# A four-layer graph network in one kernel: constants loaded later on another queue, and the last chunk in four quarters

## The chip, the cores and the metric

The kernel runs on one core of a Trainium2 chip. The metric is the device time in microseconds of one launch, as a median of several runs. The engines are TensorE (PE, with PEld for its weight loads), VectorE (DVE), ScalarE (ACT), GpSimd (POOL) and SyncE (SP). SP and ACT also issue DMAs from their own queues, and POOL can.

## The reference

`x` is 4096x128 and `adj` is 4096x4096, both float32. Four layers follow one another, each with a residual and a layer norm over 128 features (weights are 128x128, or 128x256 for W):

```python
# layer 0 (DEGREE)
inv_deg = 1.0 / (sum(adj, axis=1) + beta)
x = layernorm(x + inv_deg[:, None] * (adj @ x + beta[:, None] * x) @ kernel + bias)
# layer 1 (CONCAT)
x = layernorm(x + maximum(concat([x, adj @ x], -1) @ W.T + b, 0))
# layer 2 (BATCHNORM)
h = adj @ (x @ W) + b
h = gamma * (h - mean(h, 0)) * rsqrt(var(h, 0) + EPS) + beta
x = layernorm(x + where(h >= 0, h, 0.2 * h))
# layer 3 (SAGE)
deg = clip(sum(adj, axis=1, keepdims=True), 1.0)
x = layernorm(x + x @ W_self + (adj @ x / deg) @ W_neigh)
```

## The kernel before

Everything stays in float32. The work is the product of `adj` with 128 features, four times. A layer has 8 chunks of 512 rows of `adj` (numbered 0 to 7), and a chunk has two slabs of 4 MB, 512 rows by 2048 columns. So there are 64 slabs, and slab i belongs to chunk i // 2 of the whole program. The slabs go through the ring `raw` with three places: slab i can be loaded only when slab i - 3 has been turned by DVE and, in the DEGREE layer, also folded by POOL (`free_slab`). SP's queue loads quadrants 0 and 1 of each slab (32 partitions each), ACT's queue quadrants 2 and 3. Slabs 0 to 4 are loaded in two halves of columns, eight DMAs of 512 KB in all; later ones in four of 1 MB. Slabs 0 and 1 come with `x`.

DVE turns the slab in 32x32 squares (`turn`, L580): each call turns two blocks of 128 columns for all 512 rows into one place of the ring `turned`, which has 8 places. PE then makes two matmuls on it (`multiply`, L782), with 128x128 of features as weights and 512 columns moving, into the PSUM tile `agg`. In the trace each such float32 matmul is two records. A chunk is 16 such pairs, n = 0 to 15, so 64 records. DVE can be at most eight pairs ahead of PE.

The rest of chunk c's work is done inside chunk c + 1. `copy_agg` on ACT (L395) brings the sum into `agg_t`, with its columns put in another order; `weights` on PE (L850, called behind pair 1, `WEIGHTS_AT`) makes four matmuls of 128x128 into `y`; then DVE runs `epilogue` in four parts: combine with the residual (L630), statistics (L638), variances (L644, L646), and after the root on ACT (L402) the factors (L652 to L666). ACT normalizes (`normalize`, L408), and SP stores. `EPILOGUE_AT = (10, 11, 12, 14)` says behind which `turn` a part comes. For chunk 0 of the first layer the parts come behind (14, 15, 15, 15), and `weights` behind pair 6.

In the DEGREE layer the row sums of `adj` are made as well: POOL adds the two halves of the columns of four groups at a time (`fold_slab`, L330, four folds for each slab), and ACT sums each fold with 16 activations a slab (`sum_rows`, L365). A fold may overwrite an earlier one only when ACT has summed that. PE gathers the sums (`degrees`, L829, called at the head of `weights`), ACT copies them (`copy_degrees`, L379) and DVE inverts them (`invert`, L597 to L600) ahead of combine.

The order on each engine is the order in which the code calls these functions. Constants (weights, biases) are loaded by SP behind slab 1 (`load_constants`, L280 to L288). The last chunk of the program, chunk 7 of SAGE, has nothing behind it: when its 16 pairs are done, ACT copies the whole `agg`, PE makes `y`, DVE runs all four parts, ACT normalizes, and SP issues four stores (L277).

Of the kernel before, what the change touches and what calls it, by code (L numbers as in the profile page):

```python
# [16 lines left out]
SLABS = 2  # L17
# [8 lines left out]
SLAB_COUNT = LAYERS * CHUNKS * SLABS  # L26
LOAD = 16 * QUADRANTS
LOOPS = 16 * SLABS
CONSTANTS = 16 * 10
# [6 lines left out]
FIRST_WEIGHTS_AT, FIRST_EPILOGUE_AT = 6, (14, 15, 15, 15)  # L36
# [23 lines left out]
def gnn_layers(nc, x, adj, w_degree, bias_degree, self_loop, w_concat, bias_concat, w_batch, bias_batch,  # L60
# [4 lines left out]
    adj_slabs = adj.rearrange("(a g s r) (t q f) -> a s t q r g f", a=SLABS, g=GROUPS, r=QUAD, t=SLABS, q=QUADRANTS)  # L65
    x_by_half = x.rearrange("(a q h i j) d -> a h q j i d", a=SLABS, q=QUADRANTS, h=2, j=QUAD)
# [3 lines left out]
    with ExitStack() as ctx:  # L70
# [116 lines left out]
        loops_loaded, constants_loaded = sem("loops_loaded"), sem("constants_loaded")  # L187
# [18 lines left out]
        first_var, first_std, first_norm, first_normed = sem("first_var"), sem("first_std"), sem("first_norm"), sem("first_normed")  # L206
        leaky_done, residual_added, rows_flipped = sem("leaky_done"), sem("residual_added"), sem("rows_flipped")
# [32 lines left out]

        def load_slab(engine, i, quadrants):
            k, t = divmod(i, SLABS)
            a, s = divmod(k % CHUNKS, BLOCK_SET)
            part = slab_part(k, t)
            if i <= HALVED:
                for h in range(2):
                    half = slice(HALF * h, HALF * (h + 1))
                    loaded = slab_loaded[i % RAW_RING] if h else half_loaded[i]
                    for q in quadrants:
                        engine.dma_start(raw[lanes(q), i % RAW_RING, :, half], adj_slabs[a, s, part, q][:, :, half],  # L250
                                         ).then_inc(loaded, 16)
                    if k == 0:
                        load_x(engine, part, h, quadrants)
            else:
                for q in quadrants:
                    engine.dma_start(raw[lanes(q), i % RAW_RING, :, :], adj_slabs[a, s, part, q],
                                     ).then_inc(slab_loaded[i % RAW_RING], 16)

        def load_x(engine, a, h, quadrants):
            for q in quadrants:  # L260
                engine.dma_start(x_rows[lanes(q), a, h], x_by_half[a, h, q]).then_inc(x_loaded[a][h], 16)  # L261

# [3 lines left out]
        def whole_slab(engine, i):  # L266
            if i <= HALVED:
                half_slab(engine, i)
            engine.wait_ge(slab_loaded[i % RAW_RING], LOAD * (i // RAW_RING + 1))

        @block.sync
        def _(sp):
# [6 lines left out]
            def load_constants():  # L279
                sp.dma_start(w0[:, :], w_degree).then_inc(constants_loaded, 16)  # L280
                sp.dma_start(bias0[:, 0, :], bias_degree.partition_broadcast(P)).then_inc(constants_loaded, 16)
                sp.dma_start(w1, w_concat).then_inc(constants_loaded, 16)
                sp.dma_start(bias1[:, 0, :], bias_concat.partition_broadcast(P)).then_inc(constants_loaded, 16)
                sp.dma_start(w2[:, :], w_batch).then_inc(constants_loaded, 16)
                sp.dma_start(w3_self[:, :], w_self).then_inc(constants_loaded, 16)
                sp.dma_start(w3_neighbour[:, :], w_neighbour).then_inc(constants_loaded, 16)
                for to, a in ((bias2, bias_batch), (gamma2, gamma), (beta2, shift_batch)):
                    sp.dma_start(to[:, :], a.rearrange("(p a) -> p a", a=1)).then_inc(constants_loaded, 16)  # L288

            for i in range(SLAB_COUNT):  # L290
# [3 lines left out]
                if i == 1:  # L294
                    load_constants()
                if i % SLABS == 0 and i >= SLABS * (CHUNKS * SAGE + 3):
                    store(i // SLABS - CHUNKS * SAGE - 3)
            for c in range(CHUNKS - 3, CHUNKS):
# [652 lines left out]
```

## Time and profile before

| | before |
|---|---|
| median of 3 runs | 1004.58 us (1001.38 to 1004.82) |
| profiled execution, its own time | 1001.08 us |
| span of the profiled execution | 999.3 us |
| PE busy | 950.5 us, 95% of the span |
| DVE busy | 753.4 us, 75% |
| ACT, POOL busy | 219.2 us, 172.5 us |
| DMA | 273.69 MB at a mean of 274 GB/s |

The span is from the first to the last instruction of the trace; 1.8 us of the execution's own time lie outside it. PE is busy nearly throughout, so what can be changed are its gaps, at the start, between layers and at the end, and the number and length of its instructions. A busy share over the whole span does not tell which wait ends last in the first 130 us or behind the last chunk; that is read from the rows below.

### The profile page before, as it was taken

The numbers are of one execution on the slowest core, as the hardware profiler recorded it, in microseconds if no ns is written. First come the engines' busy times: TensorE is split into PE (matmuls) and PEld (weight loads), VectorE is DVE, ScalarE is ACT, GpSimd is POOL, SyncE is SP. The second block draws the span as 40 slices with busy tenths as digits, with TensorE's granted clock in tenths as the row PEclk, the third lists the DMA queues.
The fourth block names the chain that finished last, engine by engine and source line by source line (L and its number), as shares of the span: only waits on it lengthen the run. The fifth ranks groups of instructions, "written<-read, shape, count | busy, mean of one in ns | idle before, by whom it ended". The sixth has DMA issues, their size and how long they took to land.

```text
span 999.3 us, 7929 instructions
## 1 busy us (share of the span) xinstructions
PE 950.5 (95%) x2566; PEld 448.9 (45%) x2566; DVE 753.4 (75%) x1140; ACT 219.2 (22%) x807; POOL 172.5 (17%) x94
## 2 busy tenths in 40 slices
PE   3969999999999999999999999999979999999995
PEld 1324344444444555454554444444434444444442
DVE  1668799998977766777667777777778977787771
ACT  0354456655511101111011000000015111111101
POOL 1566577666400000000000000000003000000000
PEclk9979999999999999999999999999988999999998
DMA  8999999999999898988988999999965799999800
GB/s 228 277 341 292 317 320 303 289 298 309 289 331 280 270 292 263 278 251 270 293 260 278 310 285 307 307 309 312 303 222 169 245 328 321 323 292 292 280 0 21
DMA packets 156233, 273.69 MB, mean 274 GB/s; under 512 B 5761, under 2 KB 35361, under 8 KB 156193
## 3 DMA queue, kind: packets, MB, share of 16 engines
q1 hardware_dynamic: 81088, 137.90, 46.4%
q10 hardware_dynamic: 75040, 135.28, 43.1%
q8 instruction: 20, 0.33, 0.1%
q14 instruction: 21, 0.16, 0.1%
q0 software_dynamic: 64, 0.02, 0.0%
HBM read 271.07 MB, written 2.10 MB: 273 GB/s over the span
## 4 chain that ended last, share of the span: by engine, by line
PE 85%; SPq 6%; DMA 4%; DVE 3%; ACT 1%; issue 1%; ACTq 0%; DVEq 0%
PE agg L782 80%; DMA raw<-in_adj 4%; SPq L250 3%; PE y L850 2%; SPq L261 1%; DVE turned L580 1%; PE y_own L866 1%; PE y L848 1%; PE y_own L817 1%; ACT projected L365 1%; PE rows_turned L858 0%; PE own_turned L805 0%; ACT odd L408 0%; PE sums L829 0%; SPq L288 0%
## 5 line engine op out<-in xcount | busy, mean ns | idle before, releaser
L580 DVE STREAM_TRANSPOSE turned<-raw 128x1024 f32<-128x1024 f32 x512 | 622.3, 1234 | 199.2 <-PE agg L782 162.2
L782 PE MATMUL agg<-turned,odd 128*128 128x512 f32 x1024 | 449.9, 595 | 1.2 <-ACT odd L451 1.1
L782 PEld LDWEIGHTS agg<-turned,odd 128*128 128x128 f32 x1024 | 191.8, 191 | 226.3 <-issue 219.3
L782 PE MATMUL agg<-turned,even 128*128 128x512 f32 x512 | 228.5, 605 | 17.1 <-DVE turned L580 9.4
L782 PE MATMUL agg<-turned,projected 128*128 128x512 f32 x512 | 220.6, 592 | 0.0
L330 POOL TENSOR_TENSOR projected<-raw 128x1024 f32<-128x1024 f32 x64 | 149.0, 2363 | 96.8 <-ACT projected L365 58.0
L782 PEld LDWEIGHTS agg<-turned,even 128*128 128x128 f32 x512 | 98.2, 194 | 140.9 <-issue 113.3
L782 PEld LDWEIGHTS agg<-turned,projected 128*128 128x128 f32 x512 | 97.0, 190 | 120.5 <-issue 120.3
L365 ACT ACTIVATE projected<-projected 128x256 f32<-128x256 f32 x256 | 102.4, 401 | 16.2 <-issue 14.3
L353 POOL TENSOR_TENSOR even<-even,normed_t 128x512 f32<-128x512 f32 x7 | 8.9, 1268 | 498.5 <-ACT normed_t L438 498.5
L402 ACT ACTIVATE std<-var_eps 128x4 f32<-128x4 f32 x31 | 6.4, 205 | 217.6 <-DVE var_eps L646 217.2
L365 ACT ACTIVATION_READ_ACCUMULATOR projected<-projected 128x1 f32 x256 | 47.8, 187 | 0.0
L388 ACT ACTIVATE odd<-agg 128x512 f32<-128x512 f32 x8 | 4.8, 597 | 193.5 <-DVE bn_stats L612 193.5
L408 ACT ACTIVATE even<-new,minus_mean,rstd 128x128 f32<-128x128 f32 x64 | 26.4, 482 | 44.7 <-DVE minus_mean L666 44.7
L425 ACT ACTIVATE own_rows<-y_own,self_rstd 128x128 f32<-128x128 f32 x32 | 9.1, 368 | 76.5 <-PE y_own L817 73.5
L395 ACT ACTIVATE agg_t<-agg 128x512 f32<-128x512 f32 x24 | 14.3, 595 | 41.2 <-PE agg L782 41.0
L408 ACT ACTIVATE odd<-new,minus_mean,rstd 128x128 f32<-128x128 f32 x32 | 13.2, 482 | 35.2 <-DVE minus_mean L666 35.2
L638 DVE BATCH_NORM_STATS2 stats<-new 128x6 f32<-128x128 f32 x96 | 20.0, 270 | 0.0
L630 DVE SCALAR_TENSOR_TENSOR new<-y,inv_degree,own_rows 128x128 f32<-128x128 f32 x32 | 8.7, 335 | 14.8 <-PE y L850 14.8
L379 ACT ACTIVATE row_degrees<-sums 32x4 f32<-32x4 f32 x32 | 5.3, 164 | 37.1 <-issue 23.2
L653 DVE SCALAR_TENSOR_TENSOR newton<-rstd,var_eps 128x4 f32<-128x4 f32 x24 | 11.9, 496 | 0.8
L850 PE MATMUL y<-w_t,agg_t 128*128 128x128 f32 x64 | 12.4, 275 | 0.0
(94 smaller groups left out, 297.8 us busy)
## 6 DMA issues: line engine op xcount, KB each, us to landing
raw<-in_adj ACTq DMA_DIRECT2D x118, 1024.0 KB, 15.3
raw<-in_adj SPq DMA_DIRECT2D x118, 1024.0 KB, 13.8
raw<-in_adj SPq DMA_DIRECT2D x20, 512.0 KB, 15.8
raw<-in_adj ACTq DMA_DIRECT2D x20, 512.0 KB, 15.3
out<-even SPq DMA_DIRECT2D x32, 64.0 KB, 13.9
even<-in_x SPq DMA_DIRECT2D x8, 128.0 KB, 12.9
even<-in_x ACTq DMA_DIRECT2D x8, 128.0 KB, 13.8
normed_t<-in_L_gnn_W SPq DMA_DIRECT2D x1, 128.0 KB, 8.9
```

The lines of the kernel that those rows point to most:

```text
L250: engine.dma_start(raw[lanes(q), i % RAW_RING, :, half], adj_slabs[a, s, part, q][:, :, half],).then_inc(loaded, 16)
L261: engine.dma_start(x_rows[lanes(q), a, h], x_by_half[a, h, q]).then_inc(x_loaded[a][h], 16)
L330: nc.gpsimd.tensor_tensor(folds[:, f], raw[:, i % RAW_RING, groups, 0:HALF], raw[:, i % RAW_RING, groups, HALF:WIDTH], ALU.add).then_inc(r ...
L365: done = nc.scalar.activation(folds[:, f, g, :], folds[:, f, g, :], ACT.Copy, accum_out=row_parts[:, c % 2, t, at:at + 1])
L395: nc.scalar.activation(agg_t[:, :].rearrange("p (b q j) -> p b q j", b=BLOCK_SET, q=QUADRANTS), agg[:, e % 2, :].rearrange("p (q b j) -> p ...
L408: done = nc.scalar.activation(output_of(layer)[:, BLOCK_SET * c + b, :], unnormed(layer, c, b), ACT.Identity, scale=scale_of(layer, c)[:, ...
L580: done = nc.vector.transpose(turned[:, p % TURNED_RING].rearrange("p b (g r) -> p g b r", g=GROUPS), squares)
L638: last = nc.vector.bn_stats(stats[:, e % 2, b, :], unnormed(layer, c, b))
L653: step(nc.vector.scalar_tensor_tensor(out=scratch, in0=first, scalar=-0.5, in1=square, op0=ALU.mult, op1=ALU.mult))
L782: last = nc.tensor.matmul(agg[:, k % 2, :], operand, turned[:, p % TURNED_RING, b, :], start=n == 0 and b == 0, stop=n == PAIRS - 1 and b ...
L817: last = nc.tensor.matmul(y_own[:, columns(b)], even_t[:, c, columns(b)], w3_self[:, :], start=True, stop=True)
L850: last = nc.tensor.matmul(y[:, columns(b)], agg_t[:, columns(b)], by, start=layer != CONCAT, stop=True)
```

## The change

Three parts.

1. The constants no longer go through SP's queue. `w0` and `bias0`, which the first chunk needs, are issued by POOL behind its folds of slab 0, and the others by POOL behind chunks 2, 3 and 4 of the DEGREE layer.
2. ACT's order at the start is another one. The DMAs of its half of slabs 2 and 3 stand one by one behind each group of four activations of `sum_rows`, and `copy_agg` of the first chunk comes ahead of its issues of slab 4, the fifth slab. In later chunks of the DEGREE layer `copy_agg` and `sum_rows` of the chunk's first slab stand ahead of the load; `degrees` is called on PE behind pair 4 (pair 6 for the first chunk) and no longer ahead of `weights`, `weights` of the first chunk comes behind pair 1, and the four parts of the epilogue come behind pairs (12, 13, 14, 15). The turning of `w1` moves from chunk 1 to chunk 6.
3. The last chunk is done in four quarters of 128 rows. A quarter takes four steps of eight blocks with 128 columns moving, so four times as many matmuls of a quarter of the length. Behind each quarter follow its own copy, one `weights` matmul, its own epilogue and its own stores. The stores of the last quarter are shared by SP and ACT. The two slabs of this chunk are loaded with four times as many DMAs, each of 256 KB.

```diff
+LAST = LAYERS * CHUNKS - 1
+QUARTERS, QUARTER_STEPS, STEP_BLOCKS = 4, 4, 8
-FIRST_WEIGHTS_AT, FIRST_EPILOGUE_AT = 6, (14, 15, 15, 15)
+DEGREE_EPILOGUE_AT = (12, 13, 14, 15)
+FIRST_EPILOGUE_AT = (14, 15, 15, 15)
+FIRST_DEGREES_AT, DEGREES_AT = 6, 4
...
+            def copy_quarter(b):
+                act.wait_ge(pair_used, PAIRS * LAST + QUARTER_STEPS * (b + 1))
+                act.wait_ge(y_done, y_count(SAGE, CHUNKS - 2))
+                nc.scalar.activation(agg_t[:, columns(b)], quarter_sums(b), ACT.Copy).then_inc(quarter_copied, 1)
...
-            load(2)
-            sum_rows(0, 0)
-            load(3)
-            sum_rows(0, 1)
-            load(4)
-
+            sum_rows(0, 0, loading=2)
+            sum_rows(0, 1, loading=3)
             for c in range(1, CHUNKS):
+                copy_agg(DEGREE, c - 1)
                 if c == 1:
-                    sum_rows(c, 0)
-                copy_agg(DEGREE, c - 1)
+                    load(RAW_RING + 1)
+                sum_rows(c, 0)
                 load(SLABS * c + 3)
                 copy_degrees(c - 1)
...
+            copy_agg(SAGE, CHUNKS - 2)
+            copy_own_rows(CHUNKS - 1)
+            copy_quarter(0)
+            root(SAGE, CHUNKS - 2)
+            normalize(SAGE, CHUNKS - 2)
+            copy_quarter(1)
+            normalize_quarter(0)
+            copy_quarter(2)
+            normalize_quarter(1)
+            normalize_quarter(2)
+            copy_quarter(3)
+            normalize_quarter(3)
+            store_quarter(act, QUARTERS - 1, range(2, QUADRANTS))
...
+            def finish_quarter(b):
+                to, one, at = new[:, 1, b, :], slice(b, b + 1), BLOCK_SET * (CHUNKS - 1) + b
+                if b == 0:
+                    free_new(LAST)
+                    dve.wait_ge(own_rows_copied, CHUNKS)
+                dve.wait_ge(quarter_done, b + 1)
+                step(nc.vector.scalar_tensor_tensor(out=to, in0=quarter_rows(b), scalar=inv_degree[:, at:at + 1],
+                                                    in1=own_rows[:, b, :], op0=ALU.mult, op1=ALU.add))
...
+            def last_chunk():
+                for n in range(PAIRS):
+                    multiply_quarter(n)
+                    if n == WEIGHTS_AT:
+                        weights(SAGE, CHUNKS - 2)
+                    if n == 2:
+                        own_products(CHUNKS - 1)
+                    b, behind = divmod(n, QUARTER_STEPS)
+                    if b and behind == 0:
+                        weights_quarter(b - 1)
+                weights_quarter(QUARTERS - 1)
```

The change shows in the order of the instructions at three places. The first is SP's queue at the start, from its last issues of `x`, those of slab 1, on. Before, with `w`, `bias` and the like as the constants:

```order
L261 DMA even<-in_x 32x8x128 x2
L280 DMA w<-in_L_gnn_kernel 128x128
L281 DMA bias<-in_L_gnn_bias 128x128
L282 DMA normed_t<-in_L_gnn_W 128x256
L283 DMA bias<-in_L_gnn_b 128x128
L284 DMA w<-in_L_gnn_W 128x128
L285 DMA w_self<-in_L_gnn_W_self 128x128
L286 DMA w_neighbour<-in_L_gnn_W_neigh 128x128
L288 DMA bias<-in_L_gnn_b 128x1
L288 DMA gamma<-in_L_gnn_gamma 128x1
L288 DMA beta<-in_L_gnn_beta 128x1
L250 DMA raw<-in_adj 32x16x256 x12
```

After:

```order
L284 DMA even<-in_x 32x8x128 x2
L260 DMA raw<-in_adj 32x16x256 x12
L279 DMA raw<-in_adj 32x16x512 x100
L325 DMA out<-even 32x4x128 x4
L279 DMA raw<-in_adj 32x16x512 x4
```

Ten issues have left SP's queue, and the twelve of slabs 2, 3 and 4 stand directly behind slab 1.

The second is ACT at the same time, from its last `x` on: `projected,row_parts<-projected` are the activations of `sum_rows`, `agg_t<-agg` is `copy_agg`, `row_degrees<-sums` is `copy_degrees`. Before:

```order
L261 DMA even<-in_x 32x8x128 x2
L250 DMA raw<-in_adj 32x16x256 x4
L365 ACT_TABLE_LOAD
L365 ACTIVATE projected,row_parts<-projected 128x256 x16
L250 DMA raw<-in_adj 32x16x256 x4
L365 ACTIVATE projected,row_parts<-projected 128x256 x16
L250 DMA raw<-in_adj 32x16x256 x4
L365 ACTIVATE projected,row_parts<-projected 128x256 x16
L395 ACTIVATE agg_t<-agg 128x512
L256 DMA raw<-in_adj 32x16x512 x2
L379 ACTIVATE row_degrees<-sums 32x4 x4
```

After, from the fifth fold (the first of slab 1) on; ahead of it the four folds of slab 0 and the four DMAs of slab 2 alternate in the same way:

```order
L420 ACTIVATE projected,row_parts<-projected 128x256 x4
L260 DMA raw<-in_adj 32x16x256
L420 ACTIVATE projected,row_parts<-projected 128x256 x4
L260 DMA raw<-in_adj 32x16x256
L420 ACTIVATE projected,row_parts<-projected 128x256 x4
L260 DMA raw<-in_adj 32x16x256
L420 ACTIVATE projected,row_parts<-projected 128x256 x4
L260 DMA raw<-in_adj 32x16x256
L454 ACTIVATE agg_t<-agg 128x512
L260 DMA raw<-in_adj 32x16x256 x4
L420 ACTIVATE projected,row_parts<-projected 128x256 x16
L279 DMA raw<-in_adj 32x16x512 x2
```

Loads and sums alternate, `agg_t<-agg` has gone ahead of slab 4's four DMAs, and `row_degrees<-sums` (the next row) still stands behind the sums of slab 2 and the loads of slab 5.

The third is PE in the last chunk: `agg<-turned,odd` are the matmuls with `adj`, `y<-w_neighbour,agg_t` those of `weights`, `y_own` the residual's product. Before, from the `weights` of chunk 5 on:

```order
L850 MATMUL y<-w_neighbour,agg_t 128x128 x4
L782 MATMUL agg<-turned,odd 128x512 x26
L817 MATMUL y_own<-w_self,even 128x128 x4
L782 MATMUL agg<-turned,odd 128x512 x6
L850 MATMUL y<-w_neighbour,agg_t 128x128 x4
L782 MATMUL agg<-turned,odd 128x512 x26
L817 MATMUL y_own<-w_self,even 128x128 x4
L782 MATMUL agg<-turned,odd 128x512 x2
L850 MATMUL y<-w_neighbour,agg_t 128x128 x4
```

After, from the `weights` of chunk 6 (behind pair 1 of the last chunk) on:

```order
L978 MATMUL y<-w_neighbour,agg_t 128x128 x4
L879 MATMUL agg<-turned,odd 128x128 x8
L947 MATMUL y_own<-w_self,even 128x128 x4
L879 MATMUL agg<-turned,odd 128x128 x16
L887 MATMUL y<-w_neighbour,agg_t 128x128
L879 MATMUL agg<-turned,odd 128x128 x32
L887 MATMUL own_turned<-w_neighbour,agg_t 128x128
L879 MATMUL agg<-turned,odd 128x128 x32
L887 MATMUL rows_turned<-w_neighbour,agg_t 128x128
L879 MATMUL agg<-turned,odd 128x128 x24
L887 MATMUL rows_turned<-w_neighbour,agg_t 128x128
```

The 128-wide `weights` matmuls of the quarters stand between the steps, and only one is left behind the last step.

## Rows read from the trace of the kernel before

**Rows 1.** The page's busy time of each engine.

```profile
PE 950.5 (95%) x2566; PEld 448.9 (45%) x2566; DVE 753.4 (75%) x1140; ACT 219.2 (22%) x807; POOL 172.5 (17%) x94
```

**Rows 2.** PE's timeline, first chunks: start, us, group, idle before.

```profile
59.59 14.96 PE L782 MATMUL agg<-turned,even 128*128 128x512 f32 x28 [8.02 <-DVE turned L580]
...
98.37 15.62 PE L782 MATMUL agg<-turned,even 128*128 128x512 f32 x36
...
131.47 8.75 PE L782 MATMUL agg<-turned,even 128*128 128x512 f32 x20
```

**Rows 3.** SP's queue, timeline 30 to 80 us.

```profile
31.61 1.07 SPq L280 DMA_DIRECT2D w<-in_L_gnn_kernel  x1
...
40.46 34.74 SPq L250 DMA_DIRECT2D raw<-in_adj  x12
```

**Rows 4.** DMA in the first 100 us, 40 slices of 2.5 us.

```profile
GB/s 48 143 126 232 196 232 330 336 310 325 337 320 282 293 340 300 269 223 183 229 289 334 347 349 349 348 348 351 348 347 333 249 303 305 313 303 220 202 340 358
```

**Rows 5.** DVE's timeline in the first chunks.

```profile
41.81 1.25 DVE L580 STREAM_TRANSPOSE turned<-raw 128x1024 f32<-128x1024 f32 x1 [3.08 <-issue]
...
58.29 2.37 DVE L580 STREAM_TRANSPOSE turned<-raw 128x1024 f32<-128x1024 f32 x2 [11.19 <-DMA raw<-in_adj]
...
79.74 1.31 DVE L597 TENSOR_TENSOR degree<-row_degrees,loop_rows 128x4 f32<-128x4 f32 x1
...
81.18 2.18 DVE L599 TENSOR_SCALAR clipped<-row_degrees 128x4 f32<-128x4 f32 x1
...
83.61 1.13 DVE L630 SCALAR_TENSOR_TENSOR new<-y,inv_looped,biased 128x128 f32<-128x128 f32 x4
...
105.80 3.50 DVE L580 STREAM_TRANSPOSE turned<-raw 128x1024 f32<-128x1024 f32 x3 [5.91 <-DMA raw<-in_adj]
...
136.92 0.14 DVE L599 TENSOR_SCALAR clipped<-row_degrees 128x4 f32<-128x4 f32 x1
```

**Rows 6.** POOL's timeline, folds of slab 3.

```profile
76.36 9.29 POOL L330 TENSOR_TENSOR projected<-raw 128x1024 f32<-128x1024 f32 x4 [2.65 <-issue]
```

**Rows 7.** ACT and its queue, timeline.

```profile
32.35 9.68 ACTq L250 DMA_DIRECT2D raw<-in_adj  x4
...
75.83 0.68 ACT L379 ACTIVATE row_degrees<-sums 32x4 f32<-32x4 f32 x4
...
90.21 0.40 ACT L365 ACTIVATE projected<-projected 128x256 f32<-128x256 f32 x1
...
96.72 0.60 ACT L395 ACTIVATE agg_t<-agg 128x512 f32<-128x512 f32 x1
```

**Rows 8.** Windows: stretch, busy of PE, PEld, DVE, ACT, POOL; PE's granted clock.

```profile
55.00:59.50 4.50, 0.00 (x0) 0.00 (x0) 1.21 (x2) 3.80 (x19) 0.74 (x1) 0.50 1.10 348
...
744.40:755.00 10.60, 8.61 (x19) 4.41 (x20) 8.82 (x47) 5.51 (x14) 3.80 (x3) 0.52 0.26 83
```

**Rows 9.** The chain that ended last, chunks 6 and 7 of SAGE.

```profile
962.98 22.32 PE agg L782 x52
985.30 0.89 PE y_own L817 x8
```

**Rows 10.** The weight loads of one group, by form: busy, mean ns.

```profile
L817 PEld LDWEIGHTS y_own<-w_self,even 128*128 128x128 f32 x64 | 8.4, 192 | 3.8 <-issue 3.8
```

**Rows 11.** Timeline, chunk 6's normalize and the tail behind chunk 7.

```profile
973.92 1.65 ACT L408 ACTIVATE even<-new,minus_mean,rstd 128x128 f32<-128x128 f32 x4 [2.91 <-DVE minus_mean L666]
...
987.94 0.60 ACT L395 ACTIVATE agg_t<-agg 128x512 f32<-128x512 f32 x1 [0.57 <-PE agg L782]
...
989.86 1.12 DVE L630 SCALAR_TENSOR_TENSOR new<-y,inv_degree,own_rows 128x128 f32<-128x128 f32 x4 [14.82 <-PE y L850]
991.02 0.87 DVE L638 BATCH_NORM_STATS2 stats<-new 128x6 f32<-128x128 f32 x4
...
993.78 1.65 ACT L408 ACTIVATE even<-new,minus_mean,rstd 128x128 f32<-128x128 f32 x4 [1.03 <-DVE minus_mean L666]
995.45 1.76 SPq L277 DMA_DIRECT2D out<-even  x4
```

More of the change, by code:

```diff
@@ L543, in _ @@
             load(SLABS * CHUNKS * SAGE + 4)
-            for c in range(CHUNKS):
+            for c in range(CHUNKS - 1):
                 if c > 0:
@@ L708, in chunk @@
                     turn(layer, c, n)
-                    behind = FIRST_EPILOGUE_AT if layer == DEGREE and c == 1 else EPILOGUE_AT
+                    behind = EPILOGUE_AT
+                    if last_layer == DEGREE:
+                        behind = DEGREE_EPILOGUE_AT if last_c else FIRST_EPILOGUE_AT
                     for part, at in enumerate(behind):
@@ L754, in _, with multiply_quarter, weights_quarter @@
                 chunk(SAGE, c, SAGE, c - 1)
-            for part in range(len(EPILOGUE_AT)):
-                epilogue(SAGE, CHUNKS - 1, part)
+            for b in range(QUARTERS):
+                finish_quarter(b)
         @block.tensor
         def _(pe):
+            def multiply_quarter(n):
+                p = PAIRS * LAST + n
+                b, _, _, places = quarter_of(n)
+                u = n % QUARTER_STEPS
+                pe.wait_ge(pair_turned, p + 1)
+                if u == 0 and b > 1:
+                    pe.wait_ge(quarter_copied, b - 1)
+                for m, at in enumerate(places):
+                    last = nc.tensor.matmul(quarter_sums(b), odd[:, at, :], step_blocks(p)[:, m, :],
+                                            start=u == 0 and m == 0, stop=u == QUARTER_STEPS - 1 and m == STEP_BLOCKS - 1)
+                last.then_inc(pair_used, 1)
+            def weights_quarter(b):
+                pe.wait_ge(quarter_copied, b + 1)
+                if b == 0:
+                    pe.wait_ge(y_read, y_count(SAGE, CHUNKS - 2))
+                nc.tensor.matmul(quarter_rows(b), agg_t[:, columns(b)], w3_neighbour[:, :], start=True, stop=True,
+                                 ).then_inc(quarter_done, 1)
             def multiply(layer, c, n):
@@ L835, in weights @@
                     return
-                if layer == DEGREE:
-                    degrees(c)
                 n = y_count(layer, c)
@@ L893, in chunk @@
                     multiply(layer, c, n)
-                    if layer == DEGREE and c == 1 and n == 7:
+                    if layer == DEGREE and c == CHUNKS - 2 and n == 7:
                         turn_w1()
-                    if last_c is not None and n == (FIRST_WEIGHTS_AT if layer == DEGREE and c == 1 else WEIGHTS_AT):
+                    if last_c is not None and n == WEIGHTS_AT:
                         weights(last_layer, last_c)
+                    if last_layer == DEGREE and n == (DEGREES_AT if last_c else FIRST_DEGREES_AT):
+                        degrees(last_c)
                     if last_layer == CONCAT and n == 10:
```

139 lines of the change are left out of this document (101 added, 38 removed).

## The prediction

> **What bounds the kernel now.** I read the page's busy times first: PE is busy for 95% of the span [rows 1], so only its gaps and the length of its work count. PE's timeline gives the gaps. Between chunk 0 and chunk 1 PE sits idle for 8.02 us, until DVE has turned the first pairs of slab 2, so chunk 0 ended at 59.59 - 8.02 = 51.57; chunk 2's third pair starts at 98.37 and chunk 3's third pair at 131.47 [rows 2]. In the middle of the program a chunk is 64 records at 22.32 / 52 = 0.429 us, 27.5 us in all, and the four `weights` matmuls are 8 records at 0.89 / 8 = 0.111 [rows 9], 0.9 us. With that and some 0.4 for the sums, a DEGREE chunk takes 28.8 us when PE never waits. From 98.37 to 131.47 it took 33.1, so 4.3 us are waits too.
>
> Next, who is late. DVE waited 11.19 us for slab 2, to 58.29, and 5.91 us for slab 5, to 105.80 [rows 5]. The DMA slices show why: from 55 to 75 us both queues are full and give 347 to 351 GB/s, but from 37.5 to 50 they give 300, 269, 223, 183 and 229, and from 87.5 to 92.5 only 220 and 202 [rows 4]. SP's queue was on the constants from 31.61 to 40.46, and only then issued slabs 2 to 4, twelve DMAs in 34.74 us, 2.9 us each [rows 3]. That pace is the DMA's: twelve halves of 512 KB with ACT's twelve beside them are 12.6 MB, at 347 GB/s 36 us. An issue is held back until the queue has room. SP thus never made up for its 8.9 us, and slab 5's half on it came when ACT's queue had run dry.
>
> At the other end the path is serial: agg copy from 987.94, combine at 989.86, statistics at 991.02, normalize at 993.78, stores from 995.45 [rows 11], end at 999.3. PE's last pair ended at 987.9, so the tail is 11.4 us.
>
> **The start, step by step.** Without constants SP's twelve issues run from 31.61 to 31.61 + 34.74 = 66.4, 8.9 us earlier. ACT began its own at 32.35 [rows 7]; the sums between them run on the engine while its queue drains, so I take the same pace, to 67.1. Slab 2's first half was issued by SP from 40.46 and turned from 58.29; 8.9 us earlier is 49.4, ahead of chunk 0's end. So PE starts chunk 1 at 51.6, not 59.59, and has no cause to lose its clock there: the clock was granted at 0.50 in the window from 55 to 59.5, behind that idle time [rows 8], and the 28 records from 59.59 took 14.96 us instead of 12.0 [rows 2]. Chunk 1 could so be 11 us earlier.
>
> It will not stay so, because the next in line is ACT and DVE. Behind slab 4's issues ACT sums slab 2: 16 activations of 0.40 us, 6.4 us [rows 7], to 73.5, then `copy_degrees`, 0.7, to 74.2; before, it was done at 75.83 + 0.68 = 76.5. DVE, which before came to `invert` only at 79.74 [rows 5] behind slab 3's turns, now has slab 3 early and waits for ACT there. Invert starts at 74.3, 5.4 us earlier. Before, invert and combine took from 79.74 to 83.61 + 1.13 = 84.74, 5.0 us [rows 5], while POOL folded slab 3 (76.36 to 85.65) [rows 6]; POOL is bound to the same ACT sums and folds slab 3 at about 69 to 78, so I keep the 5.0: combine ends at 79.3. From there the steps are the same: factors, normalize, slab 3's sums from 90.21, agg copy at 96.72 [rows 7], `weights`, third pair at 98.37 [rows 2], 13.6 us behind combine. That gives 92.9, a gain of 5.4 us. PE meanwhile runs out of allowed work: pair 15 of chunk 1 ends at about 82.2, the first turn of chunk 2 is there at 79.3 + 5.0 = 84.3 (a turn, three parts of the epilogue and a turn lie behind combine), pairs 0 and 1 end at 87.9, and `weights` can start at 91.9. That is a new idle time of 4 us on PE.
>
> In chunk 2 both queues are level, so slab 5 comes at about 91 (27.3 MB at 347 GB/s, counted from the 7.3 MB of the first twelve slices [rows 4]: 30 + 58, plus some 2 to land). DVE needs it at 92, not 105.8, and the 4.3 us of waits go: 92.9 + 28.8 = 121.7 against 131.47. **The start gives 9.7 us**, the 5.4 and the 4.3. The row sums of chunk 2 and its agg copy end at about 118.6 and are needed at 120; a late DVE by over 1 us eats into that. From chunk 3 on PE sets the pace before and after.
>
> On invert: `clipped`, 128x4, took 2.18 us while POOL folded and 0.14 when POOL was idle [rows 5]. The Trainium skill, "SBUF — State Buffer", shared port pair, says that DVE and GpSimd lock one port pair for a whole instruction and the loser waits; the trace agrees. Were POOL idle at that point, the sum would be some 3 us better.
>
> The late constants cost nothing in this sum. POOL issues two of them behind its folds of slab 0, at about 35. By SP's first constant (1.07 us [rows 3]) an issue is 1 to 2 us, and POOL has nothing else to do until slab 1 is there, at 41.81 [rows 5]. Even if they land 15 us later, at 52, `w0` is not needed before pair 1 of chunk 1 ends, at 55. Without that cover PE would stand by the difference. The other eight have over 100 us. The `weights` and `degrees` calls moved on PE keep their length; the sum of a fold that now stands behind a DMA issue is at worst one issue late, 2.9 us, and POOL's next fold waits for it. The loads of later chunks stand behind 6.4 us of sums on ACT; a slab has a whole chunk of lead, so I take nothing for that.
>
> **The last chunk.** PE: 128 matmuls of 128 columns are 256 records. No row shows a long run of these; the nearest are eight at 0.111 us, which gives 28.4 us against 27.5, +0.9. The lower bound is 0.107 (a quarter of 0.429), no loss; the upper is the weight load's own 192 ns [rows 10], if loads do not hide behind so short a matmul: 49 us. I take 0.111, since in that very group the loads of 192 ns overlapped. Three quarter `weights` of 0.22 inside add 0.7. One wait is new: chunk 6's normalize takes 1.65 us and ended at 975.57 [rows 11], 16.9 us into the chunk. With the residual's product (0.9) now behind pair 2 and the slower pairs, DVE's turn 14 and factors come about 1.3 us later, and the copy of quarter 1 stands behind that normalize on ACT, to 18.8; PE asks for it at 18.1. So +0.7 there. PE's last step ends 2.3 us later than before.
>
> The tail: copy 0.35 for 0.60; `weights` 0.5 for 1.3 (988.54 to 989.86); combine 0.34 for 1.12; statistics 0.28 for 0.87; aggregates 0.2 for 0.4; the seven small instructions stay 1.5; normalize 0.49 for 1.65; two issues for four, 0.9 for 1.76; the last write's 2.1 us stays. That is -0.25 - 0.8 - 0.8 - 0.6 - 0.2 - 1.15 - 0.9 = -4.7 us. Other quarters' work must be off DVE and ACT by then: a quarter's chain is 2.5 to 3 us and a quarter of PE's work 7. The eight DMAs a slab for each queue instead of two cost 2.6 us of issue on SP, and the slab was issued a chunk ahead. **The end gives 2.4 us**, between 4 and nothing, save for the upper bound.
>
> Together 12 us: 1001.08 - 12.1 = 989.0 against the profiled execution. That one is 3.5 us under the median of the runs, 1004.58; I add half of it, 990.7.
>
> The Trainium skill, "TensorE: Matmul & The Clock Gate", back-to-back issue gap, has a rule that speaks against quarters: in a stream of loads and matmuls at 128 columns the load sets the pace too, 81 ns against 56 alone. By that factor, as an estimate, the last chunk would be 12 us longer. The eight records at 0.111 us do not show it.
>
> **Rivals.** (a) The new 4 us of idle lowers PE's clock. For it: behind the 8 us of idle, and again between the last two layers, the clock was granted at about half, there for some 10 us (744.40 to 755.00 at 0.52) [rows 8]; a loss of 5 us: 996. Against it: the new gap is half of the 8 us, and two pairs run in front of it. (b) The start gains only ACT's 2.3 us, since sums, folds and loads now hold each other up (a fold waits for sums that wait for a DMA issue), and a wait at chunk 3 stays: 1001.1 - 2.3 - 2.4 + 1.8 = 998. (c) ACT's queue is quicker or POOL is out of DVE's way, so there's no gap at chunk 2: 3 to 4 us more, 987. (d) No change: the early slabs only lengthen the wait at the sums, and the tail's gain is eaten by the slower matmuls: 1003. (e) Slower: the weight loads do not hide in a long run of 128 columns. At 192 ns a record PE needs 49 us, 20.7 more than I take: 1011. It decides from 0.111 + 12.1 / 256 = 0.158 us a record.
>
> **How the numbers follow.** Forecast 0.50, (a) 0.20, (b) 0.11, (c) 0.09, (d) 0.05, (e) 0.05. The time is the forecast's, 991. The range takes in (a), (b) and (c): 985 to 999, leaving (d), (e) and the edges. The forecast's own range is 988 to 994. A measurement tells 0.5%, 5 us, from no change; below 999.6 is faster: the forecast, (a), (c) and most of (b), 0.88. Same: (d) and the rest of (b), 0.07. Slower: 0.05.
>
> **What the profile after would show.** No constants on SP's queue, and DMA at over 330 GB/s from 37 to 75 us. PE's idle time at 51.6 gone, one of 3 to 5 us at about 88, in front of `weights`. The third pair of chunk 2 at 93 and of chunk 3 at 122. Invert at 74 to 75, waiting for ACT. Last chunk: records at 0.11 us with PE at full clock, a wait below 1 us behind pair 8, and 6.7 us from the last record to the end. I'm wrong if the queues dry up again, if slab 5 is still awaited, or if the quarter's matmuls go by 0.19.

## The result, and the profile after

| | before | after |
|---|---|---|
| median of 4 runs each, side by side | 1004.25 us | 993.87 us |
| profiled execution | 1001.08 us | 993.62 us |
| its span | 999.3 us | 991.8 us |
| busy PE | 950.5 us | 951.9 us |

The ratio is 0.9901, with a 95% interval of 0.9876 to 0.9925: some 10 us faster, within the range and 3 us behind the forecast. The two spans differ by 7.5 us, the two medians by 10.4; as the predicted sum does, the account below goes by the spans. The other 2.9 us are not accounted for by any trace here: the profiled execution of before, 1001.08 us, is faster than all four of its runs in the table (1001.38 to 1004.82). Ratios are of fast runs; in e2 below one execution of ten, at 1015.21 us, was slow and is in the median but not in the ratio.

PE's timeline of the changed kernel, first chunks, in the columns of [rows 2]:

```profile
42.70 10.97 PE L912 MATMUL agg<-turned,even 128*128 128x512 f32 x24 [1.02 <-DMA even<-in_x]
...
55.05 8.75 PE L912 MATMUL agg<-turned,even 128*128 128x512 f32 x20
63.64 0.51 PE L959 MATMUL sums<-row_parts,fold 128*128 128x16 f32 x4
64.00 13.98 PE L912 MATMUL agg<-turned,even 128*128 128x512 f32 x32
82.80 8.46 PE L912 MATMUL agg<-turned,even 128*128 128x512 f32 x12 [4.82 <-DVE turned L671]
94.11 1.16 PE L978 MATMUL y<-w,agg_t 128*128 128x128 f32 x8 [2.85 <-ACT agg_t L454]
95.10 7.01 PE L912 MATMUL agg<-turned,even 128*128 128x512 f32 x12
101.95 0.51 PE L959 MATMUL sums<-row_parts,fold 128*128 128x16 f32 x4
102.32 22.56 PE L912 MATMUL agg<-turned,even 128*128 128x512 f32 x52
...
125.61 1.88 PE L912 MATMUL agg<-turned,even 128*128 128x512 f32 x4
```

The 8.02 us of idle time at 51.6 [rows 2] are gone. In their place PE waits twice: 4.82 us ahead of pair 15 of chunk 1, and 2.85 ahead of its `weights`. Behind the first wait twelve records take 8.46 us, behind the second 7.01, where twelve at 0.429 take 5.15. The windows (columns of [rows 8]; the last three are PE's granted clock, the DMA's share and GB/s) show the clock there:

```profile
82.80:91.26 8.46, 8.46 (x12) 3.05 (x12) 7.95 (x21) 6.08 (x27) 2.47 (x3) 0.66 1.06 327
95.10:102.10 7.00, 7.00 (x17) 3.02 (x15) 5.39 (x5) 5.34 (x28) 7.00 (x4) 0.76 1.06 319
102.30:124.50 22.20, 22.20 (x54) 9.98 (x54) 21.78 (x37) 10.75 (x49) 14.43 (x10) 1.00 1.05 293
```

Chunk 3's third pair starts at 125.61 and its sums, which now stand behind that pair, are still to come (0.36 us); before, they were done at 131.47. Like for like the start gained 131.47 - 125.61 - 0.36 = 5.5 us. At the start of the last chunk, where the last pair of chunk 6 ends, 4.9 of it are left (953.80 against 958.67). The 0.6 us between are lost late in the DEGREE layer: `weights` follow one another by 28.8 us up to chunk 6, as before, and then by 29.0 and 29.1. The turning of `w1`, two records that the change moved from chunk 1 to chunk 6, is 0.2 us of it.

SP's queue has no constants, and the DMA's first 100 us (slices of 2.5 us, as [rows 4]) no trough from 37.5 to 50. There is one later, 275 and 172 GB/s from 62.5 to 67.5, and 260 and 283 from 75 to 80; what makes them was not tested:

```profile
30.26 37.27 SPq L260 DMA_DIRECT2D raw<-in_adj  x12
```

```profile
GB/s 50 136 128 239 226 277 330 339 320 319 341 322 315 337 326 294 325 348 350 347 347 347 347 351 349 275 172 328 363 345 260 283 342 344 303 333 339 361 369 316
```

DVE's timeline from `invert` and its wait for slab 5, POOL's folds beside it, and ACT with its queue:

```profile
76.03 1.77 DVE L688 TENSOR_TENSOR degree<-row_degrees,loop_rows 128x4 f32<-128x4 f32 x1 [3.28 <-ACT row_degrees L438]
77.83 0.18 DVE L689 RECIPROCAL inv_looped<-degree 128x4 f32<-128x4 f32 x1
77.93 2.17 DVE L690 TENSOR_SCALAR clipped<-row_degrees 128x4 f32<-128x4 f32 x1
80.13 0.18 DVE L691 RECIPROCAL inv_degree<-clipped 128x4 f32<-128x4 f32 x1
80.34 1.12 DVE L721 SCALAR_TENSOR_TENSOR new<-y,inv_looped,biased 128x128 f32<-128x128 f32 x4
...
96.32 3.50 DVE L671 STREAM_TRANSPOSE turned<-raw 128x1024 f32<-128x1024 f32 x3 [0.58 <-DMA raw<-in_adj]
```

```profile
70.79 9.28 POOL L367 TENSOR_TENSOR projected<-raw 128x1024 f32<-128x1024 f32 x4 [6.74 <-ACT projected L420]
```

```profile
64.42 4.44 ACTq L260 DMA_DIRECT2D raw<-in_adj  x1
...
75.32 0.68 ACT L438 ACTIVATE row_degrees<-sums 32x4 f32<-32x4 f32 x4
...
93.46 0.60 ACT L454 ACTIVATE agg_t<-agg 128x512 f32<-128x512 f32 x1
```

The four folds take 2.32 us each and end at 73.1, 75.4, 77.75 and 80.07. `degree` ends at 77.80 and `clipped` at 80.10: each lasts until the fold beside it is over. The same reading fits before: folds that end at 81.0 and 83.3 [rows 6], `degree` that ends at 81.05 and `clipped` at 83.36 [rows 5]. Slab 5 was awaited by DVE for 0.58 us, where before it was 5.91; PE did not stand for it.

The timeline of the last chunk and the tail:

```profile
970.48 1.65 ACT L467 ACTIVATE even<-new,minus_mean,rstd 128x128 f32<-128x128 f32 x4 [3.66 <-DVE minus_mean L757]
...
972.34 0.49 PE L887 MATMUL own_turned<-w_neighbour,agg_t 128*128 128x128 f32 x2 [0.45 <-ACT agg_t L491]
...
972.66 7.31 PE L879 MATMUL agg<-turned,odd 128*128 128x128 f32 x64
...
985.59 0.28 ACT L491 ACTIVATE agg_t<-agg 128x128 f32<-128x128 f32 x1 [2.46 <-PE agg L879]
985.92 0.49 PE L887 MATMUL rows_turned<-w_neighbour,agg_t 128*128 128x128 f32 x2 [0.37 <-ACT agg_t L491]
986.45 0.35 DVE L795 SCALAR_TENSOR_TENSOR new<-rows_turned,inv_degree,own_rows 128x128 f32<-128x128 f32 x1 [3.85 <-PE rows_turned L887]
...
988.85 0.49 ACT L497 ACTIVATE even<-new,minus_mean,rstd 128x128 f32<-128x128 f32 x1 [1.07 <-DVE minus_mean L804]
989.37 0.85 ACTq L316 DMA_DIRECT2D out<-even  x2
```

From the last records' end, 985.57, to the end of the span are 6.2 us. With its tail the last chunk takes 38.0 us, against 999.3 - 958.67 = 40.6 before: the end gains 2.6 us.

### The profile page after: what moved, and what is told of

Same layout as the page of the kernel before. It is cut to its first block, busy times and chain, and to the rows that moved or that the text cites. A ratio compares the mean times of both kernels' runs of the same rounds, so it can differ in the third digit from the quotient of the medians.

```text
span 991.8 us, 8382 instructions
## 1 busy us (share of the span) xinstructions
PE 951.9 (96%) x2758; PEld 465.0 (47%) x2758; DVE 757.7 (76%) x1158; ACT 219.4 (22%) x813; POOL 177.7 (18%) x104
## 4 chain that ended last, share of the span: by engine, by line
PE 86%; ACTq 5%; DVE 4%; ACT 4%; DMA 1%; issue 1%; DVEq 0%
PE agg L912 77%; ACTq L260 3%; PE agg L879 3%; ACT projected L420 2%; PE y L978 2%; ACTq L284 1%; DMA raw<-in_adj 1%; DVE turned L671 1%; PE y_own L994 1%; PE y_own L947 1%; PE y L976 1%; ACT odd L467 1%; DVE clipped L690 0%; DVE degree L688 0%; PE own_turned L935 0%
## 5 line engine op out<-in xcount | busy, mean ns | idle before, releaser
L912 PE MATMUL agg<-turned,odd 128*128 128x512 f32 x960 | 421.8, 594 | 2.1 <-ACT odd L522 1.1
L912 PEld LDWEIGHTS agg<-turned,odd 128*128 128x128 f32 x960 | 179.3, 191 | 212.2 <-issue 204.1
L912 PE MATMUL agg<-turned,even 128*128 128x512 f32 x512 | 231.4, 610 | 10.9 <-DMA even<-in_x 5.9
L879 PE MATMUL agg<-turned,odd 128*128 128x128 f32 x256 | 29.6, 275 | 0.0
L879 PEld LDWEIGHTS agg<-turned,odd 128*128 128x128 f32 x256 | 29.1, 192 | 0.5 <-issue 0.5
L690 DVE TENSOR_SCALAR clipped<-row_degrees 128x4 f32<-128x4 f32 x8 | 15.4, 1924 | 0.0
```

The costliest lines, as they stand in the source:

```text
L690: step(nc.vector.tensor_scalar(clipped[:, :], row_degrees[:, :], 1.0, None, ALU.max))
L879: last = nc.tensor.matmul(quarter_sums(b), odd[:, at, :], step_blocks(p)[:, m, :], start=u == 0 and m == 0, stop=u == QUARTER_STEPS - 1 an ...
L912: last = nc.tensor.matmul(agg[:, k % 2, :], operand, turned[:, p % TURNED_RING, b, :], start=n == 0 and b == 0, stop=n == PAIRS - 1 and b ...
```

## The experiments

The theory: the start fell short because ACT was late with the degrees and with the aggregation's copy, so that PE waited twice. The rivals: PE's clock costs the difference; or the shortfall sits in the constants or in the data. Spans below are those of the profiled executions (before 999.3, changed 991.8); the ratios are against runs of before on the same chip. Two kernels with the same start, e5 and e8, reach chunk 1's `weights` 0.7 us apart, and the intervals of e5 to e9 and e12 overlap with the changed kernel's. What an edit of 1 to 3 us did is therefore read from the places of single instructions in the traces, and the times alone do not show it.

### One part at a time: e1_start_only, e2_last_chunk_only, e3_constants_only, e4_order_only

e1 puts the last chunk back as before, e2 keeps only the quarters. e3 and e4 have the old last chunk too: e3 the late constants with the old order of steps on ACT, PE and DVE, e4 the new order with the constants back on SP. In e1 (and e3, e4):

```diff
-                if k == LAST:
-                    turn_for_quarter(n)
-                    return
...
-            for c in range(1, CHUNKS - 1):
+            for c in range(1, CHUNKS):
                 chunk(SAGE, c, SAGE, c - 1)
-            last_chunk()
+            weights(SAGE, CHUNKS - 1)
```

in e3 besides:

```diff
-            sum_rows(0, 0, loading=2)
-            sum_rows(0, 1, loading=3)
+            load(2)
+            sum_rows(0, 0)
+            load(3)
+            sum_rows(0, 1)
+            load(4)
...
             for c in range(1, CHUNKS):
+                if c == 1:
+                    sum_rows(c, 0)
                 copy_agg(DEGREE, c - 1)
-                if c == 1:
-                    load(RAW_RING + 1)
-                sum_rows(c, 0)
```

and in e4:

```diff
                 load_slab(sp, i, (0, 1))
+                if i == 1:
+                    load_constants()
```

> The changed start (constants on POOL's queue, ACT's new order) with the last chunk as it was. If the two parts add up as the traces say, this gives 4.9 us: chunk 7 of the last layer starts at 953.8 in place of 958.7, and the ratio is 0.995. Rival, the parts depend on each other (the last chunk's quarters hide or cost something in the start): anything else than 0.9945 to 0.9955, with the difference missing in the other half.

> The last chunk in quarters, with the start as it was. If the parts add up: the last chunk with its tail takes 38.0 us in place of 40.6, ratio 0.9974, and the start shows the 8.0 us of idle time again. Rival: the slabs of the last chunk in four times as many DMAs cost time as well, then less than 2.6 us.

> Only the constants are moved to POOL's queue; ACT's order at the start is as before, except that w1 is turned in chunk 6, since it comes later. Theory: the delay of SP's queue was the cause of both waits for slabs, so this alone gives most of the start's gain, 4 to 5 us: ratio 0.9955. Rival: without the loads taken apart between the sums ACT stays late and slab 2 or the row sums set the pace as before; then 0 to 2 us, and the idle time ahead of chunk 1 stays over 3 us.

> Only ACT's and PE's new order at the start; the constants stay on SP's queue. Theory: SP's half of slab 2 still comes 8.9 us late, so PE idles ahead of chunk 1 for about 8 us and slab 5 is late as before; the ratio is 0.998 to 1.002. Rival: the order alone brings the gain (the agg copy ahead of slab 4, sums without a block of loads), then 0.996 or less.

| run | median us | ratio, 95% interval | span us | to before's |
|---|---|---|---|---|
| e1_start_only | 996.21 | 0.9916 [0.9889, 0.9943] | 994.5 | -4.8 |
| e2_last_chunk_only | 1000.49 | 0.9974 [0.9937, 1.0011] | 997.1 | -2.2 |
| e3_constants_only | 998.19 | 0.9946 [0.9921, 0.9971] | 996.3 | -3.0 |
| e4_order_only | 1006.32 | 1.0019 [0.9987, 1.0051] | 1003.5 | +4.2 |

By the spans start and end add up: 4.8 + 2.2 = 7.0 of the 7.5 us, and e2's last chunk again takes 38.0 us. Within the start the parts do not add. The constants alone free PE ahead of chunk 1, but with the old order ACT's agg copy stands behind loads and sums, and PE's wait only moves (e3's PE timeline):

```profile
76.91 2.08 PE L969 MATMUL y<-w,agg_t 128*128 128x128 f32 x8 [14.22 <-ACT agg_t L453]
```

Even so they gain 3.0 us by the span, less than the theory's 4 to 5 and more than the rival's 2. The new order alone brings the copy forward, but the data are late as before, and the waits at `weights` come on top (e4's):

```profile
59.60 6.39 PE L907 MATMUL agg<-turned,even 128*128 128x512 f32 x8 [6.12 <-DVE turned L666]
...
97.46 1.16 PE L973 MATMUL y<-w,agg_t 128*128 128x128 f32 x8 [2.67 <-ACT agg_t L462]
...
131.50 2.08 PE L973 MATMUL y<-w,agg_t 128*128 128x128 f32 x8 [3.82 <-ACT agg_t L462]
```

By the spans the sum of the two is +1.2 us, together they give -4.8: the constants are worth 3 us by themselves, and the new order is worth something only with them. e2's and e4's medians don't tell those two kernels from before, so that e4 is slower is seen in its one trace alone. The constants on SP's queue also go with scatter: the 30 executions of before on that chip spread over 12.5 us, those of e1 over 2.4 and of e3 over 1.8. Why was not tested, and later kernels without them spread by up to 6.1 us on other chips.

### Is it the clock? e6_filled

Five matmuls that nobody reads fill PE's wait ahead of pair 15, so that only short pauses are left there.

```diff
                     multiply(layer, c, n)
+                    if layer == DEGREE and c == 1 and n == 14:
+                        for _ in range(5):
+                            nc.tensor.matmul(y_own[:, :], ident[:, :], even[:, 0:BLOCK_SET, :]...)
```

> The changed kernel with five 512-column matmuls (4.3 us) that nobody reads, on PE ahead of pair 15 of chunk 1, in its idle time of 4.8 us; it computes in addition, and leaves nothing out. It keeps PE busy there. Theory: the first stretch at half clock goes, but it costs nothing, since PE then waits at the weights for ACT's copy, which comes at 94.06 anyway: the time stays within 2 us of the changed kernel, and the gap ahead of the weights grows from 2.9 to about 6 us. Rival: the two stretches at half clock cost their full 5.2 us; then the ratio to before is 0.985.

994.41 us, ratio 0.9899 [0.988, 0.9919], span 992.7. PE's timeline and windows:

```profile
82.94 1.98 PE L912 MATMUL agg<-turned,even 128*128 128x512 f32 x4 [0.91 <-DVE turned L671]
86.70 3.70 PE L912 MATMUL agg<-turned,even 128*128 128x512 f32 x8 [1.78 <-DVE turned L671]
94.22 2.07 PE L978 MATMUL y<-w,agg_t 128*128 128x128 f32 x8 [3.82 <-ACT agg_t L454]
96.09 7.28 PE L912 MATMUL agg<-turned,even 128*128 128x512 f32 x12
```

```profile
78.00:91.00 13.00, 9.71 (x22) 3.63 (x20) 12.38 (x29) 5.69 (x25) 5.54 (x3) 1.00 1.07 332
```

The clock is full through the first stretch, and `weights` still start at 94.22: the 3.3 us that the first fall costs lie in front of a wait for ACT and cost nothing. The second fall, behind the wait at `weights`, comes all the same, and it is longer: `weights` take 2.07 us for 1.16 and the twelve records behind them 7.28 for 7.01. These 1.2 us cover the span's 0.9 us over the changed kernel. This fall has no such cover.

### Is it ACT's order? e5_degrees_early, e9_agg1_early, e10_agg12_early

e5 puts chunk 0's degrees copy ahead of the sums of slab 2, which it does not need:

```diff
                     load(RAW_RING + 1)
+                    copy_degrees(0)
                 sum_rows(c, 0)
                 load(SLABS * c + 3)
-                copy_degrees(c - 1)
+                if c > 1:
+                    copy_degrees(c - 1)
```

> The changed kernel, with the copy of chunk 0's row sums on ACT set ahead of the 16 activations that sum slab 2 (it stood behind them). Theory: this copy's place holds DVE's invert and with it the whole row up to the weights of chunk 1, so invert starts at about 72.8 in place of 76.0, the weights at 90.6 in place of 94.1, and PE's idle time of 4.8 us ahead of pair 15 falls to about 1.5: 3.5 us faster than the changed kernel, ratio to before 0.9865. Rival: the row is held by POOL's folds and slab 3's sums, which come 0.7 us later now; then nothing, or 0.7 us slower.

991.46 us, ratio 0.9873 [0.9851, 0.9895], span 989.5, 2.3 us under the changed kernel. PE and DVE:

```profile
78.53 1.98 PE L914 MATMUL agg<-turned,even 128*128 128x512 f32 x4 [0.59 <-DVE turned L673]
83.46 5.40 PE L914 MATMUL agg<-turned,even 128*128 128x512 f32 x8 [2.95 <-DVE turned L673]
91.77 2.07 PE L980 MATMUL y<-w,agg_t 128*128 128x128 f32 x8 [2.91 <-ACT agg_t L454]
```

```profile
72.39 1.11 DVE L690 TENSOR_TENSOR degree<-row_degrees,loop_rows 128x4 f32<-128x4 f32 x1
...
73.63 2.19 DVE L692 TENSOR_SCALAR clipped<-row_degrees 128x4 f32<-128x4 f32 x1
```

DVE no longer waits for ACT, the combine stands 4.3 us earlier, and `weights` 2.3 where 3.5 were expected. The wait ahead of pair 15 falls from 4.82 to 0.59 us, but one of 2.95 opens ahead of chunk 2's first pair, whose turn stands behind DVE's factors. It stays, at 2.9 to 3.2 us, in e8 to e11. The wait at `weights` stays too: its copy stands behind sixteen sums. The next two kernels, on top of e5 and e7 (below), bring that copy forward too, for chunk 1 (e9) and for chunks 1 and 2 (e10):

```diff
-                copy_agg(DEGREE, c - 1)
+                if c == 1 or c > 3:
+                    copy_agg(DEGREE, c - 1)
...
+                if c <= 2:
+                    copy_agg(DEGREE, c)
```

(that is e10; e9 has `c > 2` and `c <= 1`).

> The two changes of e5_degrees_early and e7_copy_first, and of the first slab the aggregation's copy of chunk 1 stands on ScalarE ahead of that chunk's sums of the second slab (it needs nothing of them). Theory: TensorE's gap ahead of chunk 1's weights (5.14 us in e8_both) is ScalarE's order, so the weights follow the pair before at about 86 to 88 us instead of 92.5, and the clock doesn't fall there; chunk 2's copy still stands behind its sums, so part comes back as a wait of about 4 us ahead of chunk 3's weights. 2 to 3 us faster than e8_both, or less, about 989. Rival, the gap is the slab's data and not the order: the weights stay at 91 to 92.5 and the time at 992.

> As e9_agg1_early, and the copies of chunks 1 and 2 both stand ahead of the sums. Theory: the wait that e9_agg1_early still has at chunk 3 is gone too, chunk 3's third pair starts at 117 to 118 us instead of 123.9 in e8_both, 5 to 6 us faster than e8_both, about 986, ratio 0.981. Rival: slab 5's data come last there (a DMA wait of 2 to 4 us at about 95 us), and it is 1 to 2 us faster than e8_both alone.

e9: 990.13 us, 0.9853 [0.9822, 0.9884], span 986.9. e10: 987.94 us, 0.9835 [0.9806, 0.9863], span 985.5. In e9 chunk 1's `weights` run at 87.00 without a wait and at full clock, and the wait turns up at the `weights` called inside chunk 3 (2.91 us, where some 4 were expected):

```profile
87.00 1.05 PE L983 MATMUL y<-w,agg_t 128*128 128x128 f32 x8
...
118.88 1.23 PE L983 MATMUL y<-w,agg_t 128*128 128x128 f32 x8 [2.91 <-ACT agg_t L454]
```

In e10 that one is gone too, and chunk 3's third pair starts at 117.17, as expected, 6.8 us earlier than in e8_both (123.93). But 2.52 us of wait appear at the `weights` called inside chunk 4, whose copy was left behind the sums:

```profile
116.27 1.05 PE L983 MATMUL y<-w,agg_t 128*128 128x128 f32 x8
117.17 5.32 PE L917 MATMUL agg<-turned,even 128*128 128x512 f32 x12
...
147.77 1.16 PE L983 MATMUL y<-w,agg_t 128*128 128x128 f32 x8 [2.52 <-ACT agg_t L454]
```

By the spans e10 is 3.9 us faster than e8_both, between the two theories. The rival's wait came as well, DVE awaits slab 5 for 2.89 us, to 95.89, but PE's timeline has no wait from 93.41 to 116.27. The order of ACT is the cause of the wait at `weights`; one copy moved forward hands part of it to the next chunk.

### The last chunk's wait: e7_copy_first, e8_both

```diff
             root(SAGE, CHUNKS - 2)
+            copy_quarter(1)
             normalize(SAGE, CHUNKS - 2)
-            copy_quarter(1)
             normalize_quarter(0)
```

> The changed kernel, with the copy of quarter 1 ahead of chunk 6's normalize on ACT. PE's wait of 0.45 us ahead of that quarter's weights, and the 0.1 us around it, go; the rest stays: ratio to before 0.9896 to 0.990, the span of the last chunk 37.4 in place of 38.0. Rival: normalize comes later by the copy's 0.3 us and DVE's first quarter with it, and the wait comes back at quarter 2.

> The edits of the two runs on the early copy of the row sums and on quarter 1's copy, together. By the theory 4.0 us faster than the changed kernel, 989.9 us, ratio 0.986; if the two do not add up, the larger of the two alone.

e7: 992.93 us, 0.9892 [0.987, 0.9915], span 990.7. Quarter 1's `weights` now follow without a wait (971.38), and the last chunk takes 37.25 us for 38.0, so the 0.45 us of wait and what hung on it were worth 0.75. e8, which has e5's edit too: 991.91 us, 0.9872 [0.9848, 0.9895], span 989.4, with a last chunk of 37.24 us; its start came out 0.7 us later than e5's (`weights` at 92.49), so the two gains do not show as a sum.

### The short instructions beside POOL: e11_degrees_psum, e12_psum_only

One line: the degrees' row sums live in PSUM. e11 is e10 with it, e12 the changed kernel with it.

```diff
-        row_degrees = sbuf("row_degrees", [P, BLOCK_SET])
...
         y_own = psum("y_own", [P, CHUNK])
+        row_degrees = y_own[:, 0:BLOCK_SET]
```

> As e10_agg12_early, and the degrees' row sums are kept in PSUM instead of SBUF. Theory: VectorE's two small instructions on them (2.17 and 1.77 us for 128x4 values in the trace of the changed kernel) are long because they read SBUF while GpSimd folds, so they take about 0.2 us each there, and the combine starts some 3.5 us earlier; the whole is 0 to 3 us faster than e10_agg12_early. Rival: their time is not that port, they stay near 2 us and the time stays that of e10_agg12_early.

> The changed kernel with one line moved: the degrees' row sums are kept in PSUM instead of SBUF, ScalarE's order as in the changed kernel. Theory: of the 4.3 us that VectorE spends there on the degrees (1.77, 0.18, 2.17 and 0.18 us) some 3.7 go, the combine starts at 76.7 instead of 80.34, TensorE's gap ahead of chunk 1's last pair falls from 4.82 to about 1.2, and its weights follow at 90.5 to 91.5 instead of 94.11 us; 2.5 to 3.5 us faster than the changed kernel, about 990.5. Rival: GpSimd's fold then falls together with the small instructions of the normalization instead, they take 1 to 2 us each and give it back, and the time stays within 1 us of the changed kernel's.

e11: 985.28 us, 0.9809 [0.9781, 0.9837], span 981.3. e12: 991.97 us, 0.9891 [0.9875, 0.9907], span 990.0. DVE's timeline of e11, and POOL's:

```profile
72.18 0.12 DVE L693 TENSOR_TENSOR degree<-y_own,loop_rows 128x4 f32<-128x4 f32 x1
...
72.43 0.13 DVE L695 TENSOR_SCALAR clipped<-y_own 128x4 f32<-128x4 f32 x1
...
76.42 1.38 DVE L742 TENSOR_SCALAR var_eps<-mean_var 128x4 f32<-128x4 f32 x1
...
78.28 1.81 DVE L749 SCALAR_TENSOR_TENSOR newton<-rstd,var_eps 128x4 f32<-128x4 f32 x1
80.13 1.18 DVE L751 TENSOR_TENSOR newton<-newton,rstd 128x4 f32<-128x4 f32 x1
```

```profile
70.77 9.31 POOL L367 TENSOR_TENSOR projected<-raw 128x1024 f32<-128x1024 f32 x4 [6.68 <-ACT projected L420]
80.02 1.27 POOL L378 TENSOR_TENSOR biased<-even,bias 128x512 f32<-128x512 f32 x1
```

`degree` and `clipped` take 0.12 and 0.13 us beside a running fold: their length was POOL, and it goes once their operand is not in SBUF. But three instructions further on, which still read SBUF alone, now stretch instead: to 77.80, where a fold ends, to 80.09, where the last fold ends, and to 81.31, where POOL's `biased` ends. Both theories were right in part: the combine starts 3.6 us earlier than in e10, and the normalization's factors, behind it, only 0.9. The `weights` called inside chunks 2 and 3 come 0.9 and 1.0 us earlier (86.46 for 87.37, 115.27 for 116.27). The rest of the 4.2 us between the two spans comes at those inside chunk 4, which start at 144.07 for 147.77: e10's wait of 2.52 us there is gone. In e12 the combine starts at 76.53 (from 80.34), 3.8 us earlier. `var_eps`, now beside POOL's `biased` (which ends at 81.12), takes 1.01 us, to 81.14, and gives 0.8 of that back, so the factors are 3.0 us earlier. Behind them ACT's issue of the next slab lasts 2.63 us at 82.82 where it lasted 0.51, the sums stand behind it, and `weights` follow at 92.67, 1.4 us earlier than in the changed kernel. Its span is 1.8 us under the changed kernel's, less than expected and more than the rival's 1 us.

## Why the prediction was right, and where it was off

- **The direction, the two places and the end** held. Start and end gain separately, by e1 and, in its trace, e2. The end was forecast at 2.4 us and measured at 2.6. By its terms: 64 records in 7.15 us are 0.112 us each (forecast 0.111), at full clock, with weight loads of 192 ns beside them, so rival (e) is out. The wait at quarter 1 was 0.45 us (0.7). PE's last step ended 2.5 us later in the chunk (2.3). From the last record to the end 6.2 us (6.7).
- **The idle time of 8 us at 51.6 gone, the constants at no cost** held. POOL's two issues took 0.58 and 0.55 us, and no wait in the trace is for a constant that was moved.
- **The start, 9.7 us, was too much: 5.5 like for like** (the forecast compared the third pairs and did not count the sums that now stand behind them, 0.36). The step that failed is "combine ends at 79.3": it ended at 81.46. First, ACT's issues for slab 4 ended at 68.86 and not at 67.1: SP's twelve began 1.3 us earlier than taken, but took 37.27 us and not 34.74. The 34.74 came from a stretch in which ACT issued eight of its twelve; now it issued all twelve beside them, and the prediction's own count, 12.6 MB at 347 GB/s, gives 36. The sums took their 6.4 us and the degrees were there at 76.0, not 74.2: 1.8 us. Second, I kept 5.0 us for `invert` and combine "while POOL folded", as if it were a length. It is a time to stand at: `degree` and `clipped` each end with a fold of POOL, so they took 4.3 us where before they took 3.9. Together 2.2, and chunk 2's third pair started 2.2 us late, at 95.10 for 92.9.
- **Rival (a) happened, at 1.9 us of its 5.** The sum had the clock's loss at nothing, and one wait of 4 us at about 88. There were two, 4.82 us to 82.80 and 2.85 to 94.11, and the clock fell behind both. I had given the fall 5 us; the first, 3.3 us, lay in front of the wait for ACT and cost nothing (e6). The second cost 7.01 - 5.15 = 1.9 us. 95.10 + 28.8 + 1.9 = 125.8, measured 125.61: the chunk's other steps were as forecast. In e9, where `weights` do not wait, the clock is not lost and the twelve records behind them take 5.16 us, so the 1.9 is the wait's.
- **Three smaller readings were off and cost nothing here.** Slab 5 was to come at 91 and came at 96.3, so it was still awaited, by DVE for 0.58 us: one of the prediction's own signs of being wrong, in a small measure. The DMA was to stay over 330 GB/s from 37 to 75 us and fell to 172. And the 220 and 202 GB/s that the prediction puts at 87.5 to 92.5 us stand at 90 to 95 in [rows 4].
- **The other rivals.** The start gained more than (b)'s 2.3 us, and no wait of PE stayed at chunk 3; (c) needed a quicker ACT, and it was slower; (d) and (e) are out by the result.
- **So the start's shortfall** is 1.8 (ACT's queue), 0.4 (POOL's folds) and 1.9 (the clock), 4.1 us, of 9.7 - 5.5 = 4.2. That the waits at pair 15 and at `weights` are ACT's order and no lack of data is shown by e5 and e9; the wait of 2.9 us ahead of chunk 2's first pair outlasts both, and how ACT's queue shares the DMA with SP's was only read, not varied.
- **The nearness of the number is in part luck.** The predicted sum was 989.0 us for the profiled execution, and it took 993.62: 4.6 us worse, the 4.2 us of shortfall in the start and the 0.6 lost later, less 0.2 gained at the end. The forecast of 990.7 had half of the distance between median and profiled execution added, 1.7 us that no step of the kernel stands for, and so it lies only 3.2 us below the median of 993.87. That is between the forecast and (a)'s 996.

## What to carry over

A transfer brought forward pays only as far as the engine behind it can follow: write down the in-order list of that engine (here ACT: issues, sums, degrees, agg copy), and move ahead whatever doesn't need what it stands behind; in e11 that, the wait in the last chunk and the row sums in PSUM brought the median from 993.87 to 985.28 us, 8.6 us more on top of the change's own 10.4. Ask of each new idle time on TensorE whether work or another wait stands behind it: only in front of another wait does the lost clock cost nothing. And price a short VectorE instruction on SBUF beside a GpSimd one not by its length but by where that GpSimd instruction ends.

## What the hardware showed that I had not expected

- VectorE's TENSOR_TENSOR, TENSOR_SCALAR and SCALAR_TENSOR_TENSOR on 128x4 values lasted until GpSimd's current instruction ended, where all that they read was in SBUF: 2.17 us in place of 0.14 [rows 5], and 0.13 with the operand in PSUM. The Trainium skill, "SBUF — State Buffer", on its two separate sides, says that a VectorE instruction with two SBUF inputs or in a two-port mode and a GpSimd instruction lock each other out for a whole instruction; the trace agrees, to within 0.1 us of the folds' ends. RECIPROCAL (0.18 us), the transposes (1.25) and the statistics (0.83 for four) on SBUF were not held up.
- Short matmuls of 128 columns in fp32 keep 0.112 us a record, in stretches of 16 to 64 records, 256 in all, with a weight load reported at 192 ns for each of them. The Trainium skill, "TensorE: Matmul & The Clock Gate", back-to-back issue gap, has load and matmul together set the spacing at 128 columns. In this kernel a quarter of a 512-column record is 0.107 us, so the loads can have added 0.005 us at most.
- Where VectorE was earlier, ScalarE's DMA issue behind its first normalize was asked for earlier and lasted longer: 0.51 us at 85.80 became 2.63 at 82.82 in e12 and 2.54 at 83.06 in e10. An issue asked for early is not one that is done early.
